# Five matmuls instead of six for the down product of an expert page: high and low weights of the last 48 columns in one operand

**Profile.** How to read it: one execution, slowest core, us unless ns; L and a number is a source line. 1 busy time by engine, 2 the same in 40 slices (tenths; PEclk the granted TensorE clock), 3 DMA queues, 4 the chain that set the end, 5 groups by cost and what they waited for, 6 DMA issues and landing times. The chain is left out here.

```text
span 2578.9 us, 49993 instructions
## 1 busy us (share of the span) xinstructions
PE 2418.3 (94%) x16944; PEld 2246.0 (87%) x16944; DVE 1800.7 (70%) x5081; ACT 1487.7 (58%) x3693; POOL 1137.7 (44%) x1414
## 2 busy tenths in 40 slices
PE   6999999999999999999999999999997899999993
PEld 6999999889898988888898889888987899889993
DVE  5776767776777777777777767767776755666665
ACT  3555555565555555565655555556554666666663
POOL 3333333335353534344444444343534655566443
PEclk9999999999999999999999999999999999999997
DMA  3422303022120202120111121111102755777765
GB/s 99 143 75 83 128 22 133 19 81 67 34 70 28 72 24 81 60 72 30 66 49 59 36 89 65 36 63 33 58 21 96 231 167 159 220 209 216 195 188 155
DMA packets 161781, 240.59 MB, mean 93 GB/s; under 512 B 48240, under 2 KB 122496, under 8 KB 161024
## 3 DMA queue, kind: packets, MB, share of 16 engines
q1 hardware_dynamic: 137184, 178.34, 22.5%
q0 software_dynamic: 24352, 59.05, 7.1%
HBM read 144.74 MB, written 96.07 MB: 93 GB/s over the span
## 5 line engine op out<-in xcount | busy, mean ns | idle before, releaser
L780 POOL TENSOR_SCALAR prob<-prob,rtotal 128x1024 f32<-128x1024 f32 (+7 forms) x512 | 384.8, 752 | 1091.8 <-DVE rtotal L979 1089.6
L1028 DVE TENSOR_TENSOR pTl<-ps_t,pTh 128x512 fp32r<-128x512 f32 (+3 forms) x768 | 410.4, 553 | 142.1 <-ACT pTh L905 139.4
L851 ACT ACTIVATE prob<-ps_s,least 128x1024 f32<-128x1024 f32 (+7 forms) x512 | 378.3, 739 | 144.7 <-DVE least L974 143.7
L905 ACT ACTIVATE pTh<-ps_t 128x512 fp32r<-128x512 f32 (+3 forms) x768 | 348.7, 490 | 79.4 <-PE ps_t L1169 79.2
L974 DVE CUSTOM_DVE_ANT_0 ps_s<-ps_s,mask 128x1024 f32<-128x1024 f32 (+7 forms) x512 | 387.1, 756 | 8.3 <-PE ps_s L1120 8.0
L1169 PE MATMUL ps_t<-ident,prob 128*128 128x128 f32 x2304 | 345.5, 276 | 33.3 <-DVE lg L249 13.8
L1132 PE MATMUL ps_w<-pTh,vh 128*128 128x256 f32 (+1 forms) x1280 | 354.7, 277 | 14.0 <-DVE pTl L1028 10.8
L1132 PE MATMUL ps_w<-pTh,vl 128*128 128x256 f32 (+1 forms) x1280 | 360.2, 281 | 0.0
L1132 PE MATMUL ps_w<-pTl,vh 128*128 128x256 f32 (+1 forms) x1280 | 358.5, 280 | 0.0
L1169 PEld LDWEIGHTS ps_t<-ident,prob 128*128 128x128 f32 x2304 | 261.8, 141 | 70.3 <-POOL prob L780 27.5
L1442 POOL DMA_INDIRECT parts<-acc,tags x224 | 221.5, 989 | 209.9 <-ACT acc L1501 182.9
(11 more groups left out here) (212 smaller groups left out, 6015.3 us busy)
## 6 DMA issues: line engine op xcount, KB each, us to landing
sorted<-in_blank SPq DMA_DIRECT2D x8, 3626.0 KB, 14.2
copies<-res SPq DMA_DIRECT2D x32, 768.0 KB
shared<-parts SPq DMA_DIRECT2D x24, 768.0 KB
shared<-in_wqk SPq DMA_DIRECT2D x64, 256.0 KB, 3.5
xs<-sorted SPq DMA_DIRECT2D x112, 128.0 KB
acc<-sorted SPq DMA_DIRECT2D x112, 128.0 KB
shared<-in_both SPq DMA_DIRECT2D x16, 608.0 KB, 5.1
shared<-in_wv SPq DMA_DIRECT2D x32, 256.0 KB, 3.9
```

The costliest lines, as they stand in the source:

```text
L780: pool.tensor_scalar(e, e, rtotal[:, r % 4:r % 4 + 1], 1.0, ALU.mult, ALU.mult).then_inc(prob_ok, 1)
L851: act.activation(probs(r, nb * n).rearrange("p (b n) -> p b n", b=nb), ps_s[:, r % 2, 0:nb, 0:n], ACT.Exp, bias=least[:, r % 4:r % 4 + 1], ...
L905: act.activation(turned(0, s, 4 * n, nb)[:, :, half * P:(half + 1) * P], src, ACT.Copy).then_inc(tr_hi, 1)
L1028: dve.tensor_tensor(lo, src, hi.bitcast(F32), ALU.subtract).then_inc(tr_lo, 1)
```

**Starting point.**

| what | value |
|---|---|
| time, median of 3 runs | 2580.25 us (2578.08 to 2583.59) |
| the profiled execution's own time | 2580.72 us |
| its span | 2578.9 us |
| TensorE (PE) busy | 2418.3 us, 94% |
| weight load (PEld) busy | 2246.0 us, 87% |
| VectorE (DVE) busy | 1800.7 us, 70% |
| ScalarE (ACT) busy | 1487.7 us, 58% |
| GpSimd (POOL) busy | 1137.7 us, 44% |

**Computes.**

```python
x = x + layernorm(attention(layernorm(x)))          # 4 batches x 1024 rows x 256, 16 heads
h = layernorm(x)
scores = softmax(h @ gate_w.T)                      # 16 experts
topk_w, topk_idx = top_k(scores, 6)
for e in range(16):                                 # w_gate, w_up: [16,176,256]; w_down: [16,256,176]
    out = silu(h @ w_gate[e].T) * (h @ w_up[e].T) @ w_down[e].T
    y = y + cw[:, e:e+1] * out                      # cw: weight of e for this row, 0 if not chosen
x = x + layernorm(y)
```

**Modification.** The operand for the second chunk of the hidden values is widened from 48 to 128 columns: columns 0 to 47 hold the hidden values, columns 64 to 111 hold them again, the rest are zero. The weights of this chunk are laid out in the same way: rows 0 to 47 high, rows 64 to 111 low. One matmul then gives high x high and high x low of the chunk, and the down product takes five matmuls. GpSimd makes the second copy of the 48 columns for each page (`h_twice`), and the second transpose of the page waits for it. In the weight slots GpSimd takes half of the low part of the gate and up weights over from VectorE, and gives up the second chunk of the down weights.

```diff
-        wdn = [sb(f"wdn{z}", [P, E, 2, D], F32R) for z in "hl"]
+        wdn = sb("wdn", [P, E, 2, D], F32R)
+        wdn_lo = sb("wdn_lo", [P, E, D], F32R)
+        HALF = P // 2
...
-        hid = sb("hid", [P, 2, F])
+        hid = sb("hid", [P, 2, 2 * P])
...
             def weight_load(e):
                 if e > 2:
                     sp.wait_ge(gu_lo, e - 2)
-                    sp.wait_ge(dn_lo, e - 2)
+                    sp.wait_ge(dn_last, e - 2)
+                    sp.wait_ge(gu_last, e - 2)
...
 # GpSimd
                 if 0 <= t + 4 < E:
                     e = t + 4
                     pool.wait_ge(dn_hi, e + 1)
-                    pool.tensor_tensor(wdn[1][:, e], raw_dn[e % 3], wdn[0][:, e].bitcast(F32), ALU.subtract).then_inc(dn_lo, 1)
+                    pool.tensor_tensor(wdn_lo[:, e], raw_dn[e % 3][:, 0], wdn[:, e, 0].bitcast(F32), ALU.subtract).then_inc(dn_lo, 1)
+                    pool.wait_ge(gu_hi, e + 1)
+                    pool.tensor_tensor(wgu[1][:, e, 1], raw_gu[e % 3][:, 1], wgu[0][:, e, 1].bitcast(F32), ALU.subtract).then_inc(gu_last, 1)
+                if in_use(t, 1):
+                    n = t + 1
+                    pool.wait_ge(h_ok, n + 2)
+                    pool.tensor_copy(hid[:, n % 2, P + HALF:P + HALF + F - P], hid[:, n % 2, P:F]).then_inc(h_twice, 1)
                 if in_use(t, -1):
                     n = t - 1
                     pool.wait_ge(y_ok, n + 1)
...
 # VectorE
-            dve.memset(bank_h[:], 0.0).then_inc(h_ok, 1)
+            dve.memset(hid[:], 0.0).then_inc(h_ok, 1)
...
-                    dve.tensor_tensor(wgu[1][:, e], raw_gu[e % 3], wgu[0][:, e].bitcast(F32), ALU.subtract).then_inc(gu_lo, 1)
+                    dve.tensor_tensor(wgu[1][:, e, 0], raw_gu[e % 3][:, 0], wgu[0][:, e, 0].bitcast(F32), ALU.subtract).then_inc(gu_lo, 1)
+                    dve.wait_ge(dn_hi, e + 1)
+                    dve.tensor_tensor(wdn[HALF:, e, 1], raw_dn[e % 3][HALF:, 1], wdn[HALF:, e, 1].bitcast(F32), ALU.subtract).then_inc(dn_last, 1)
...
 # TensorE
-                    for c in range(2):
-                        rows = min(P, F - c * P)
-                        last = pe.transpose(ps_h[0:rows, c], hid[:, t % 2, c * P:c * P + rows], ident[:])
-                    last.then_inc(h_t, 1)
+                    pe.transpose(ps_h[:, 0], hid[:, t % 2, 0:P], ident[:])
+                    pe.wait_ge(h_twice, t + 1)
+                    pe.transpose(ps_h[:, 1], hid[:, t % 2, P:], ident[:]).then_inc(h_t, 1)
...
                     if n < E:
+                        pe.wait_ge(dn_last, E if n == 14 else n + 1)
                         pe.wait_ge(dn_lo, E if n == 14 else n + 1)
-                    for p, (a, z) in enumerate(PASSES):
-                        for c in range(2):
-                            last = pe.matmul(ps_y[:, n % 2], hT[a][:, n % 2, c], wdn[z][:, bass.ds(e_down, 1), c].rearrange("p e d -> p (e d)"),
-                                             start=(p == 0 and c == 0), stop=(p == 2 and c == 1))
-                    last.then_inc(y_ps, 1)
+                    pe.matmul(ps_y[:, n % 2], hT[0][:, n % 2, 0], w0, start=True, stop=False)
+                    pe.matmul(ps_y[:, n % 2], hT[0][:, n % 2, 1], w1, start=False, stop=False)
+                    pe.matmul(ps_y[:, n % 2], hT[0][:, n % 2, 0], w0_lo, start=False, stop=False)
+                    pe.matmul(ps_y[:, n % 2], hT[1][:, n % 2, 0], w0, start=False, stop=False)
+                    pe.matmul(ps_y[:, n % 2], hT[1][0:HALF, n % 2, 1], w1_hi, start=False, stop=True).then_inc(y_ps, 1)
```

More of the change, by code:

```diff
@@ L1289, in experts @@
         h_ok = sem("h_ok")
+        h_twice = sem("h_twice")
+        dn_last = sem("dn_last")
+        gu_last = sem("gu_last")
         h_t = sem("h_t")
@@ L1491, in _ @@
                     n = t + 2
+                    if n == 0:
+                        act.wait_ge(h_ok, 1)
                     act.wait_ge(gu_ps, n + 1)
-                    act.activation(hid[:, n % 2], ps_gu[:, n % 2, 0:F], ACT.Silu).then_inc(silu_ok, 1)
+                    act.activation(hid[:, n % 2, 0:F], ps_gu[:, n % 2, 0:F], ACT.Silu).then_inc(silu_ok, 1)
                 if in_use(t, -1):
@@ L1604, in _ @@
                     dve.wait_ge(w_in[e % 3], (e // 3 + 1) * DMA)
-                    dve.tensor_copy(wdn[0][:, e], raw_dn[e % 3]).then_inc(dn_hi, 1)
+                    dve.tensor_copy(wdn[:, e], raw_dn[e % 3]).then_inc(dn_hi, 1)
                     dve.wait_ge(gu_hi, e + 1)
-                    dve.tensor_tensor(wgu[1][:, e], raw_gu[e % 3], wgu[0][:, e].bitcast(F32), ALU.subtract).then_inc(gu_lo, 1)
+                    dve.tensor_tensor(wgu[1][:, e, 0], raw_gu[e % 3][:, 0], wgu[0][:, e, 0].bitcast(F32), ALU.subtract).then_inc(gu_lo, 1)
+                    dve.wait_ge(dn_hi, e + 1)
+                    dve.tensor_tensor(wdn[HALF:, e, 1], raw_dn[e % 3][HALF:, 1], wdn[HALF:, e, 1].bitcast(F32), ALU.subtract).then_inc(dn_last, 1)
                 gap(t, 3)
@@ L1611, in _ @@
                     dve.wait_ge(silu_ok, n + 1)
-                    a = hid[:, n % 2]
+                    a = hid[:, n % 2, 0:F]
                     dve.tensor_tensor(a, ps_gu[:, n % 2, F:F2], a, ALU.mult).then_inc(h_ok, 1)
@@ L1707, in _ @@
                         pe.wait_ge(gu_lo, n + 1)
+                        pe.wait_ge(gu_last, n + 1)
                     for p, (a, z) in enumerate(PASSES):
@@ L1718, in _ @@
                     if n < E:
+                        pe.wait_ge(dn_last, E if n == 14 else n + 1)
                         pe.wait_ge(dn_lo, E if n == 14 else n + 1)
-                    for p, (a, z) in enumerate(PASSES):
-                        for c in range(2):
-                            last = pe.matmul(ps_y[:, n % 2], hT[a][:, n % 2, c], wdn[z][:, bass.ds(e_down, 1), c].rearrange("p e d -> p (e d)"),
-                                             start=(p == 0 and c == 0), stop=(p == 2 and c == 1))
-                    last.then_inc(y_ps, 1)
+                    w0, w1 = (wdn[:, bass.ds(e_down, 1), c].rearrange("p e d -> p (e d)") for c in range(2))
+                    w0_lo = wdn_lo[:, bass.ds(e_down, 1)].rearrange("p e d -> p (e d)")
+                    w1_hi = wdn[0:HALF, bass.ds(e_down, 1), 1].rearrange("p e d -> p (e d)")
+                    pe.matmul(ps_y[:, n % 2], hT[0][:, n % 2, 0], w0, start=True, stop=False)
[3 more added lines that the diff above has]
+                    pe.matmul(ps_y[:, n % 2], hT[1][0:HALF, n % 2, 1], w1_hi, start=False, stop=True).then_inc(y_ps, 1)
                 for u, o in units_at(t):
@@ L1772 @@
     both[:, :, C * 2 * F:C * 2 * F + D] = back[:, 0:P]
-    both[:, 0:F - P, C * 2 * F + D:] = back[:, P:F]
+    for first in (0, P // 2):
+        both[:, first:first + F - P, C * 2 * F + D:] = back[:, P:F]
     at = np.arange(P)
```

**Forecast.** TensorE was taken to set the page stage's pace, now waiting for GpSimd's copy: 36 us lost around sends, plus 12, minus 9 in calm slots, 39 us slower. Forecast 2619 us, range 2588 to 2648.

**Effect.** The edit cost 3.7% of the run time.

| | before | after |
|---|---|---|
| time, median | 2580.42 us | 2676.68 us (2675.72 to 2678.33) |
| ratio after / before | | 1.0373, 95% interval 1.0355 to 1.0391 |
| span of the profiled execution | 2578.9 us | 2676.2 us |

The account below looks back on a forecast made before the run.

Parts of the forecast that it names:

- GpSimd's copy would hold TensorE up, above all in slots with routing sends: Page stage: TensorE waits for the copy behind GpSimd's DMA; about 66 slots with or near sends lose 36 us.
- the gain of 9 us: Calm page slots: the loop allows about 2.07 us, so slots keep only 0.07 us, over some 130 slots.
- the loop: Scaling, GpSimd's DMA and copy in turn: about 2.07 us a calm slot, 4.14 to about 5.4 us per two with sends.
- The fifth matmul would cost what the others cost, 0.12 us: Down product: two matmuls take 0.24 us, so the dropped one saves 0.12 us a page; no term for half rows.
- One matmul less would be worth 27 us if nothing waited: Page stage on TensorE: 0.12 us a page over 224 pages; most stays, about 2556 us, if TensorE hardly waits.
- The weight slots and stores would cost some 12 us with the small copies: GpSimd: stores of 1.35 us, small copies for sends and fuller weight slots add about 12 us.
- The wider second transpose would cost nothing: TensorE's transpose of the second chunk: nothing added for its width, since its output is as long as before.

**Why the prediction was wrong in size.**

The kernel became 96 us slower for two reasons, both shown by runs. TensorE waits for the second copy of the 48 columns, which stands in GpSimd's queue behind DMA issues: with that copy on VectorE the changed kernel took 2617.7 us instead of 2676.68, 59 us less. And the fifth matmul works on 64 of the 128 rows, which breaks the overlap of the weight loads (its own starts 0.21 us after the matmul before it starts, and not with it): over all rows the changed kernel took 2640.45 us, 36 us less. With both undone it took 2570.57 us, 8 us faster than the kernel before (2578.52 us on that chip). In sum: -8 for the rest of the change, five matmuls instead of six among it, +70 for the copy on GpSimd (2570.57 to 2640.45), +36 for the 64 rows on top (2640.45 to 2676.68), which is the 98 us between 2578.52 and 2676.68. Taken in the other order the shares are +47 for the 64 rows and +59 for the copy.

- **GpSimd's copy would hold TensorE up, above all in slots with routing sends: right in the mechanism, too small in the sum.** The forecast added 36 us around the sends and 12 us for stores, small copies and weight slots, and took off 9 us for calm slots: 39 us slower. With the fifth matmul over all rows, so that this wait alone was left, the kernel was 62 us slower (2640.45 against 2578.52). The 96 slots around the sends took 40 us more (258.9 against 218.5), the weight slots 18 us more (53.8 against 36.0), and the other 115 slots 3 us more, so the gain of 9 us did not come: calm slots, in which nothing is routed, were put at 2.07 us and took 2.13 us, as in the kernel before. Slots around the sends were put at 2.7 us; their median was 2.76 us, and 2.70 us with the full-row matmul. Some of that fit is luck: the loop counted one send in two slots for all 66 slots, but 30 of them have a send each, which by the same loop would make 2.07 + 1.26 = 3.33 us. With the full-row matmul these 30 took 2.74 us on average, and the other 36 took 2.73 us.
- **The fifth matmul would cost what the others cost, 0.12 us: this step failed, and it put the time outside the range (2619 us forecast, 2588 to 2648).** The forecast read 0.24 us for a pair of down matmuls, took 0.12 us for the one that goes, and so left the five that remain at 0.12 us each, with no term for the last of them, which uses half of the rows. In the trace after, it starts 0.21 us after the one before it and the next instruction starts 0.32 us after it. Three steps of 0.12 and these two make 0.89 us for the five, where six took 0.70 us; the transpose after that is late too, 0.16 us behind the one before it, where it was 0.11 us. The change that was to shorten TensorE's part of a page by 0.12 us made it 0.19 us longer. The cost was 36 us beside the wait for GpSimd, 47 us without that wait (2617.7 against 2570.57), and 54 us in the kernel before, where half the rows of one matmul were left out and nothing else was changed. Without it the time would have been 2640 us, inside the range.
- **One matmul less would be worth 27 us if nothing waited: reached in no run.** With both costs undone 8 us were left: the 12 weight slots took 5.5 us more than before, and the 211 others 13.6 us less, about 0.06 us a slot and not 0.12. Calm slots fell from 2.13 to 2.06 us, not to 2.02. That run also has an extra product of 0.21 us a page on VectorE, so it does not show what the saving is by itself.
- **The weight slots and stores would cost some 12 us with the small copies: the weight slots alone cost more.** These 12 slots grew by 17 us, by 5.5 us with the copy on VectorE. The copy stands behind the split of the weights there, and each of these slots waits for it: from one second transpose to the next it takes 4.18 us (2014.97 to 2019.15 us), in which GpSimd is busy for 3.22 us with two parts of the split, the copy and a DMA, and otherwise mostly waits for VectorE's part of the split. TensorE's clock is not the cause, though it was granted at 0.76 on average over these slots and at 0.89 before: slots at the full 2.4 GHz took 4.18 us, those with a lower clock 4.19 to 4.45 us. GpSimd's share of the weight split, now 256 and 352 columns in two instructions, took 0.91 and 1.13 us, where 512 columns took 1.56 us before. That this split is the cause of the 5.5 us was not tried.
- **The wider second transpose would cost nothing: borne out.** With both costs undone the second transpose starts 0.11 us after the first and the next instruction 0.11 us after that, at 128 columns; with 48 columns, in the kernel before, both steps were 0.11 us.

On the 64 rows the Trainium skill has a sentence, under "TensorEngine Tiling (Array Packing)", Tiling Modes, Key Properties: "Mode switching requires drain". By that page's list of configurations 64 x 128 is a mode of its own. The trace fits that: the load for the 64-row matmul started 0.21 us after the start of the matmul before it, while the load of a full-row matmul started together with it. That this drain is what holds the load back is not shown; no run here tries it by itself.

**What to carry to other kernels.**

In this kernel's stream of full-row matmuls one on half of the rows was not cheaper: rows of zeros cost nothing, while the matmul on 64 rows took 0.29 us more of TensorE's time in the two steps around it (0.21 + 0.32 against 0.12 + 0.12 us). When a change drops an instruction, read the form of each that remains, not only their number. And before work is given to an engine with idle time, look at what stands ahead of it in that engine's queue: GpSimd was 44% busy, but each copy stood behind a DMA issue of 1 us or two, and the engine that waited was the one that set the pace.

**What the runs showed of the hardware that was not expected.**

A 64-row matmul among 128-row matmuls gave up the overlap with both neighbours: 0.21 us after the one before and 0.32 us ahead of the next, 0.12 us each with all rows. The second instruction behind it was late too, 0.16 us after the first and not 0.11. Its weight load took 0.18 us, against 0.19 us for the full one. The records show no wait for it: with half the rows left out of one matmul a page, and nothing else changed, TensorE counts as busy for 62 us more (2479.8 against 2418.3), so the cost is seen in start times and not as idle time.
